# A two-layer kernel on eight cores: first-layer transfers reordered, distance strips regrouped over two buffers, table making moved beside later MLP products

## The chip, the cores and the metric

The program runs on all 8 NeuronCores of one Trainium2 chip, one image of the batch on each core, with no exchange between cores. The time is the device time in microseconds (us) of the slowest core. The kernel before took 1231.26 us (median of three runs, 1226.61 to 1237.46). The profile is of one execution.

## What is computed

`x` is [8, 56, 56, 128]. Layer 0 is a spectral block. It makes two views of the image, one along the height and one along the width, each [448 rows, 896 samples], and puts both through the same branch:

```python
freq = rfft(z)                                  # 449 bins
mask = abs(high) >= param                       # the bins from 225 on
rec  = irfft(concat([low, high * mask]))[..., ::2]
branch = z + rec @ mlp_w.T                      # 896 x 448 weights
```

With `c = x @ mlp_c_w.T` and two small products of the branches' means, `a` and `b`, its output is `h1 * b + w1 * a + c * (a + b)`.

Layer 1 is attention over the 3136 tokens of an image with 8 heads of 16 channels, a bias on every score that depends on the distance |dh| + |dw| of the two tokens, an output projection, the residual and a layer norm:

```python
scores = q @ k.T / sqrt(16) + spatial_bias[:, 0][dist]
out = layernorm(softmax(scores) @ v @ wo + bo + x) * gamma + beta
```

## The kernel before

**Two blocks.** `front` (line 65) computes layer 0 and the tables of the distance bias. `layer1` (line 522) computes the rest, and starts when every engine is through with `front`. In each block the five engines have instruction streams of their own, written out by hand in a fixed order, and wait for each other only by semaphores. No planner puts the order together: an engine whose next instruction waits holds everything behind it.

**TensorE in `front`.** First come two small products that make the plane of biases by distance (`plane`, lines 289 and 291). Then `forward` (L215), the transform of the height view and of the width view, 64 matmuls. Then `recover(0)` (L230), the inverse transform of the height branch, whose result VectorE adds and subtracts into `rec` (L450). Then for the height branch (r = 0) eight products `grow(0, i)` with the 896 x 448 weights in `mlp_t` (L245, 4 matmuls each; the profile counts each float32 matmul as two instructions, so x8), a `mix(i)` ahead of each (L271: a chunk of the image by `chan_plus`, the channel matrix plus the identity; the eighth is L275, a product of the sums of x), and three `turn` transposes (L259) after the fifth product. Then `recover(1)`, four more turns, and the same for the width branch (r = 1) without mixes, with `reweight` (L284, L285) at its end. The first instruction of TensorE in `layer1` is L1022.

**ScalarE** copies each product of `grow` out of its PSUM bank (L345), each mix into `x_t` (L353), and rounds the strips of the distance table to half precision (`tables`, L362). Product n of `grow` waits until the copies of product n - 2 are done; mix m waits until mix m - 2 is copied. ScalarE also starts the load of the width branch's weights into `mlp_t` after product (0, 7).

**VectorE** separates the bins (`part`), masks them (`mask(r)`, L425 to L438), makes `chan_plus` (L495), sums x over rows and columns (L497, L498, which need the whole of x; ScalarE's mix copies write over x, so they wait for the sums), makes the low half of each strip (L481, two instructions a strip, semaphore `strip_split`), and takes in the turns (L462, L466, L470).

**GpSimd** copies the high half of each strip into `bias` (L196) and starts the transfers that carry each group's part over to the other partitions (L201).

**The strips.** The plane is written to memory eight times with shifted rows (`planes_scratch`, L148), and read back as 13 strips of 8 x 104 elements per partition (`near`, L519 in `load_strips`). One call of `load_strips` issues 16 transfers, each for 8 partitions. `near` holds three strips; the strips come in groups of three (and a last of one), a group's load waiting on `strip_split` until the strips before it have been used. `FIRST_TABLES` (strips 0 to 2) are made by ScalarE ahead of all mixes and products and by VectorE after the sums of x; `TABLES_BEFORE_PRODUCT` puts strips 3, 4 and 5 ahead of the copies of product (0, 0), and the others later.

**SyncE's queue** issues, in order: the small inputs, z_h, the transform matrices, thresholds, z_w, `inv`; the eight plane writes; a wait for them; the load of group 0; the height branch's weights (`mlp_t`), the identity, x, the channel matrix; then groups 1 and 2 (each behind its wait), the weights of layer 1, and groups 3 and 4.

Of the kernel before, what the change touches and what calls it, by code (L numbers as in the profile page):

```python
# [19 lines left out]
KT = 112  # L20
# [8 lines left out]
BW = 8  # L29
# [35 lines left out]
def front(nc, a, w, scr):  # L65
# [4 lines left out]
    STRIPS = 3  # L70
    GROUPS_OF_STRIPS = [range(r, min(r + STRIPS, NR)) for r in range(0, NR, STRIPS)]
    with ExitStack() as ctx:
# [14 lines left out]
        small = sb("small", [128, W + 3 * DIAG])  # L87
        near = sb("near", [128, STRIPS, STRIP + 8])
        quarter, mirror = small[0:H, 0:W], small[0:W, W:W + DIAG]
# [19 lines left out]
        quarter_in, plane_ready, plane_copied = sem("quarter_in"), sem("plane_ready"), sem("plane_copied")  # L109
        planes_kept, near_in = sem("planes_kept"), sem("near_in")  # L110
# [9 lines left out]
        near_rows = lambda r: near[:, r % STRIPS, 0:STRIP].rearrange("p (h s w) -> p s h w", s=NR, w=BW)  # L120
        block_rows = lambda t: t.rearrange("p s (h w) -> p s h w", w=BW)
# [7 lines left out]
        def _(sp):  # L129
# [22 lines left out]
            sp.dma_start(mlp_t[:], a["mlp_h1_t"].rearrange("(k p) c -> p k c", p=KT)).then_inc(mlp_in[0], 16)  # L152
            sp.dma_start(w["ident"][:], a["ident"]).then_inc(small_in, 16)
            sp.dma_start(w["x_t"][:], a["x_t"]).then_inc(xt_in, 16)
            sp.dma_start(w["chan_t"][:], a["mlp_c_t"]).then_inc(small_in, 16)
# [18 lines left out]

            for strips in GROUPS_OF_STRIPS[3:]:
                sp.wait_ge(strip_split, 2 * strips[0])
                load_strips(sp, scr, near, strips, near_in)
            sp.wait_ge(weights_in, (10 + HEADS) * 16)
# [25 lines left out]
        def _(pe):  # L204
# [93 lines left out]
            for what, i in order(0)[0]:  # L298
                if what == "grow":
                    mix(i)  # L300
                do[what](0, i)
# [11 lines left out]
        def _(act):  # L313
# [44 lines left out]
            def tables(strips):  # L358

                for r in strips:  # L360
                    act.wait_ge(near_in, (r // STRIPS + 1) * 2 * BW * 16)
                    nc.scalar.copy(block_rows(w["max_bias"][:, r]), near_rows(r)).then_inc(strip_rounded, 1)  # L362
# [8 lines left out]
            for r in range(2):  # L371
                if r == 0:
                    recover(0)
                    square(1)
                    tables(FIRST_TABLES)
                else:
                    recover(1)
                for i in range(8):
                    tables(TABLES_BEFORE_PRODUCT.get((r, i), ()))
                    if r == 0:  # L380
                        mix(i)
# [12 lines left out]
        def _(dve):  # L394
# [97 lines left out]
            recover(0)  # L492
            mask(1)
            dve.wait_ge(small_in, 32)
# [3 lines left out]
            nc.vector.tensor_reduce(w["reweight"][:, 1, :], w["x_t"][:].rearrange("c (h w) -> c h w", w=W), AX.X, ALU.add).then_inc(x_summed, 1)  # L498
            tables(FIRST_TABLES)
            for r in range(2):  # L500
# [10 lines left out]
def load_strips(eng, scr, near, strips, done):  # L511
# [3 lines left out]
    for half in range(2):  # L515
        for ih in range(BW):
            p0 = ih // 4 * BT + half * 32 + ih % 4 * BW
            src = bass.AP(t.tensor, t.offset + (strips[0] * BW + BW - 1 - ih) * SPAN, [[DIAG * SPAN, BW], [STRIP, len(strips)], [1, STRIP]])
            eng.dma_start(near[p0:p0 + BW, 0:len(strips), 0:STRIP], src).then_inc(done, 16)  # L519

# [824 lines left out]
```

## Time and profile before

| | us |
|---|---|
| median of three runs | 1231.26 (1226.61 to 1237.46) |
| the profiled execution, its own time | 1228.74 |
| its span, slowest core (core 5) | 1226.8 |
| spans of the eight cores | 1216.3 to 1226.8 |
| TensorE busy | 1115.6 (91% of the span) |
| VectorE busy | 951.4 (78%) |
| ScalarE busy | 716.1 (58%) |
| GpSimd busy | 122.0 (10%) |

The span runs from the first to the last instruction of a core. On core 5 `front` takes the first 196.6 us of it. The 40 slices of the page show TensorE busy in nine tenths or more of every slice from the eighth on, while it is idle for much of the third and fourth. Times in the rows are counted from the span's start. In a row of a timeline an idle time in square brackets is the idle time of the engine just before it, with what ended it.

### The profile page before, as it was taken

The numbers are of one execution on the slowest core, as the hardware profiler recorded it, in microseconds if no ns is written. First come the engines' busy times: TensorE is split into PE (matmuls) and PEld (weight loads), VectorE is DVE, ScalarE is ACT, GpSimd is POOL, SyncE is SP. The second block draws the span as 40 slices with busy tenths as digits, with TensorE's granted clock in tenths as the row PEclk, the third lists the DMA queues.
The fourth block names the chain that finished last, engine by engine and source line by source line (L and its number), as shares of the span: only waits on it lengthen the run. The fifth ranks groups of instructions, "written<-read, shape, count | busy, mean of one in ns | idle before, by whom it ended". The sixth has DMA issues, their size and how long they took to land.

```text
span 1226.8 us, 60134 instructions; the slowest of 8 cores (1216.3 to 1226.8 us)
## 1 busy us (share of the span) xinstructions
PE 1115.6 (91%) x25627; PEld 463.4 (38%) x25627; DVE 951.4 (78%) x3136; ACT 716.1 (58%) x1521; POOL 122.0 (10%) x121
## 2 busy tenths in 40 slices
PE   8335896999999999999999999999999999999995
PEld 4112443344434343434343333334343433434332
DVE  4753546999989898989888898988888888888213
ACT  2203222315767676767777776766666767666772
POOL 1032225400000000000000000000101010010210
PEclk9666777999999999999999999999999999999997
DMA  7723522630000000000000000000000001000000
GB/s 176 148 46 72 117 66 71 188 89 3 4 12 12 12 12 12 12 12 12 12 12 5 18 4 19 5 20 4 19 12 19 12 3 27 4 19 3 19 11 9
DMA packets 34288, 40.87 MB, mean 33 GB/s; under 512 B 8625, under 2 KB 30406, under 8 KB 33894
## 3 DMA queue, kind: packets, MB, share of 16 engines
q1 hardware_dynamic: 32534, 32.52, 11.3%
q8 instruction: 203, 3.33, 1.1%
q0 software_dynamic: 736, 2.77, 1.1%
q10 hardware_dynamic: 752, 1.74, 0.6%
q14 instruction: 63, 0.52, 0.1%
HBM read 25.66 MB, written 8.58 MB: 28 GB/s over the span
## 4 chain that ended last, share of the span: by engine, by line
PE 74%; DVE 4%; issue 4%; ACT 2%; POOL 0%; ACTq 0%; DVEq 0%
PE l_ps L982 25%; PE l_ps L905 14%; PE l_ps L920 10%; PE l_ps L945 10%; PE l_ps L933 10%; PE l_ps L1019 1%; DVE neg_max L1141 1%; ACT branch_rows L1095 1%; DVE summed L1129 1%; PE l_ps L993 1%; PE l_ps L1008 1%; PE l_ps L1012 1%; ACT ctx_raw L1103 1%; PE l_ps L1009 1%; DVE partial L1129 1%
## 5 line engine op out<-in xcount | busy, mean ns | idle before, releaser
L1129 DVE CUSTOM_DVE_ANT_0 summed<-l_ps,max_bias 128x448 f16<-128x448 f32 x1372 | 789.6, 622 | 90.4 <-PE l_ps L905 86.5
L1095 ACT ACTIVATE branch_rows<-l_ps 128x448 f32<-128x448 f32 x1372 | 641.3, 548 | 273.3 <-PE l_ps L945 272.8
L982 PE MATMUL l_ps<-branch_rows,v 128*32 128x448 f32 x2800 | 335.7, 551 | 10.4 <-ACT ctx_raw L1103 10.2
L905 PE MATMUL l_ps<-ks,qs 64*32 64x448 f16 x5488 | 276.3, 355 | 9.2 <-DVE partial L1129 9.1
L920 PE MATMUL l_ps<-bias,id 64*32 64x448 f16 x5488 | 257.8, 350 | 5.9 <-ACT branch_rows L1095 5.8
L945 PE MATMUL l_ps<-neg_rows,pick 64*32 64x448 f16 x5488 | 260.9, 349 | 0.0
L933 PE MATMUL l_ps<-qs,ks 64*32 64x448 f16 x5488 | 257.8, 349 | 0.0
L905 PEld LDWEIGHTS l_ps<-ks,qs 64*32 64x32 f16 x5488 | 107.3, 90 | 303.0 <-DVE partial L1129 246.8
L1129 DVE DVE_READ_ACCUMULATOR2_ANT partial<- 128x1 f32 x1372 | 113.9, 83 | 0.0
L982 PEld LDWEIGHTS l_ps<-branch_rows,v 128*32 128x32 f32 x2800 | 55.3, 108 | 141.6 <-ACT branch_rows L1095 105.7
L920 PEld LDWEIGHTS l_ps<-bias,id 64*32 64x32 f16 x5488 | 80.3, 91 | 65.3 <-ACT branch_rows L1095 41.7
L933 PEld LDWEIGHTS l_ps<-qs,ks 64*32 64x32 f16 x5488 | 81.0, 92 | 40.8 <-issue 0.6
L945 PEld LDWEIGHTS l_ps<-neg_rows,pick 64*32 64x32 f16 x5488 | 81.8, 93 | 28.9 <-issue 1.1
L481 DVE TENSOR_TENSOR bias<-near,max_bias 32x832 f16<-32x832 f32 x26 | 33.2, 1279 | 46.5 <-ACT max_bias L362 45.8
L245 PE MATMUL front_ps<-mlp_t,dft 112*120 112x448 f32 x128 | 67.6, 692 | 1.5 <-ACT samples L345 1.5
L833 POOL TENSOR_TENSOR ctx<-ctx_raw,recip 128x448 f32<-128x448 f32 x7 | 8.0, 1142 | 511.3 <-DMA recip<-inverse_scratch 511.3
L271 PE MATMUL front_ps<-x_t_sb,chan_plus 128*128 128x448 f32 x14 | 9.3, 754 | 46.2 <-ACT x_t_sb L353 28.7
L362 ACT CAST max_bias<-near 128x832 f16<-128x832 f32 x13 | 11.1, 883 | 65.1 <-DMA near<-planes_scratch 65.1
L196 POOL COPY bias<-max_bias 32x832 f16<-32x832 f16 x26 | 33.6, 1293 | 107.6 <-DVE bias L481 106.5
L245 PEld LDWEIGHTS front_ps<-mlp_t,dft 112*120 112x120 f32 x128 | 29.7, 235 | 36.4 <-issue 33.7
L845 POOL TENSOR_SCALAR res<-res,moments,newton 128x128 f32<-128x128 f32 x24 | 18.7, 792 | 211.7 <-DVE newton L1225 211.7
L1192 DVE COPY res<-l_ps 128x512 f32<-128x512 f32 x7 | 4.8, 692 | 44.9 <-PE l_ps L1012 44.9
(127 smaller groups left out, 518.1 us busy)
## 6 DMA issues: line engine op xcount, KB each, us to landing
stacks_scratch<-ctx SPq DMA_DIRECT2D x28, 224.0 KB, 2.6
near<-planes_scratch SPq DMA_DIRECT2D x64, 78.0 KB
qs<-stacks_scratch SPq DMA_DIRECT2D x28, 112.0 KB, 3.0
recip<-inverse_scratch SPq DMA_DIRECT2D x52, 56.0 KB, 2.1
bias<-bias POOLq DMA_DIRECT2D x8, 312.0 KB, 7.7
samples<-in_z_h SPq DMA_DIRECT2D x4, 392.0 KB, 7.1
samples<-in_z_w SPq DMA_DIRECT2D x4, 392.0 KB, 12.6
mlp_t<-in_mlp_h_t SPq DMA_DIRECT2D x1, 1568.0 KB, 19.3
```

The source lines that it names most:

```text
L196: nc.gpsimd.tensor_copy(w["bias"][rows, within, r], w["max_bias"][rows, r]).then_inc(high_copied, 1)
L245: last = nc.tensor.matmul(ps[0:GP + W, IB + n % 2, 0:HALF], rec[:, k, pair * 2 * GP:pair * 2 * GP + GP + W], mlp_t[:, k, hf * HALF:(hf + 1 ...
L481: nc.vector.tensor_tensor(block_rows(w["bias"][rows, within, r]), near_rows(r)[rows], block_rows(w["max_bias"][rows, r]), ALU.subtract).th ...
L845: last = nc.gpsimd.tensor_scalar(res[:, u, :], res[:, u, :], moments[:, u, 0:1], newton[:, 0, u:u + 1], ALU.subtract, ALU.mult)
L905: last = nc.tensor.matmul(ps[32 * quarter:32 * quarter + 32, bank, 0:CH], qs[n % XB][part, pair, first:first + 32], ks[g][part, pair, keys ...
L920: nc.tensor.matmul(ps[32 * quarter:32 * quarter + 32, bank_of(unit), 0:CH], id64[half_of(j), j % 2 * 32:j % 2 * 32 + 32], w["bias"][half_o ...
L933: nc.tensor.matmul(ps[32 * quarter:32 * quarter + 32, bank_of(unit), 0:CH], ks[g][half_of(j), pair, first:first + 32], qs[n % XB][half_of( ...
L945: last = nc.tensor.matmul(ps[32 * quarter:32 * quarter + 32, bank_of(unit), 0:CH], pick[half_of(j), head, :], neg_rows[n % 2][half_of(j), ...
L982: last = nc.tensor.matmul(ps[32 * j:32 * j + 32, CB, 0:CH], v[:, v0:v0 + 32], p[unit % PB][:], start=t == 0, stop=t == KTILES - 1, skip_gr ...
L993: last = nc.tensor.matmul(ps[:, bank, 0:CH], (wq, wk)[what - SIDE_Q][:], strip(0, CH), start=True, stop=True)
L1095: nc.scalar.activation(p[unit % PB][:], ps[:, bank_of(unit), 0:CH], ACT.Exp).then_inc(exp_done, 1)
L1129: nc.vector.tensor_tensor_reduce(summed[unit % 2][:], ps[:, AB + unit % MAXIMA, 0:CH], bias.rearrange("p s t -> p (s t)"), 1.0, LOWEST, AL ...
```

## The change

Five things change, all in `front`. The height branch's weights are issued ahead of the plane writes, and the identity, the channel matrix and x after those writes and ahead of the wait for them. The strips come in five groups, of 3, 2, 3, 2 and 3, by turns in `near` and in a second buffer laid over `y[0]` (which `recover(0)` reads, hence a wait on `rec_ready` ahead of group 1), and each row of a group is read as one contiguous piece. The tables of a strip are made beside products (0, 5) to (1, 7), none ahead of the first product. The mixes, one before each product until now, start before product (0, 2). VectorE does the sums of x ahead of `mask(1)` where they came after it.

```diff
-    GROUPS_OF_STRIPS = [range(r, min(r + STRIPS, NR)) for r in range(0, NR, STRIPS)]
+    GROUPS_OF_STRIPS = [(0, 1, 2), (3, 4), (5, 6, 7), (8, 9), (10, 11, 12)]
...
-        near = sb("near", [128, STRIPS, STRIP + 8])
+        near = sb("near", [128, STRIPS, STRIP])
...
-        FIRST_TABLES = (0, 1, 2)
-        TABLES_BEFORE_PRODUCT = {(0, 0): (3, 4, 5), (0, 5): (6,), (0, 6): (7,), (0, 7): (8,),
-                                 (1, 1): (9,), (1, 2): (10,), (1, 3): (11,), (1, 7): (12,)}
+        TABLES_BEFORE_PRODUCT = {(0, 5): (0, 1), (0, 6): (2,), (0, 7): (3, 4), (1, 1): (5,), (1, 2): (6, 7), (1, 3): (8,),
+                                 (1, 4): (9,), (1, 5): (10,), (1, 6): (11,), (1, 7): (12,)}
+        MIX_BEFORE_PRODUCT = {2: (0,), 3: (1,), 4: (2, 3), 5: (4,), 6: (5,), 7: (6, 7)}
+        second_near = y[0][:].rearrange("p i c -> p (i c)")[:, 0:2 * STRIP].rearrange("p (s c) -> p s c", s=2)
+        buffer_of = lambda g: second_near if g % 2 else near
...
             sp.dma_start(inv[:], a["inv"]).then_inc(inv_in, 16)
+            sp.dma_start(mlp_t[:], a["mlp_h1_t"].rearrange("(k p) c -> p k c", p=KT)).then_inc(mlp_in[0], 16)
             sp.wait_ge(plane_copied, 2)
             for iw in range(BW):
                 sp.dma_start(scr["planes"][iw], plane[:, BW - 1 - iw:BW - 1 - iw + SPAN]).then_inc(planes_kept, 16)
+            sp.dma_start(w["ident"][:], a["ident"]).then_inc(small_in, 16)
+            sp.dma_start(w["chan_t"][:], a["mlp_c_t"]).then_inc(small_in, 16)
+            sp.dma_start(w["x_t"][:], a["x_t"]).then_inc(xt_in, 16)
             sp.wait_ge(planes_kept, BW * 16)
-            load_strips(sp, scr, near, GROUPS_OF_STRIPS[0], near_in)
-            sp.dma_start(mlp_t[:], ...)  # and ident, x_t, chan_t
-            for strips in GROUPS_OF_STRIPS[1:3]:
-                sp.wait_ge(strip_split, 2 * strips[0])
-                load_strips(sp, scr, near, strips, near_in)
+            for g in range(3):
+                if g == 1:
+                    sp.wait_ge(rec_ready, 4)
+                if g == 2:
+                    sp.wait_ge(strip_split, 2 * 3)
+                load_strips(sp, scr, buffer_of(g), GROUPS_OF_STRIPS[g], near_in[g % 2])
...                                             # the weights of layer 1, as before
-            for strips in GROUPS_OF_STRIPS[3:]:
-                sp.wait_ge(strip_split, 2 * strips[0])
+            for g in (3, 4):
+                sp.wait_ge(strip_split, 2 * GROUPS_OF_STRIPS[g - 1][0])
+                load_strips(sp, scr, buffer_of(g), GROUPS_OF_STRIPS[g], near_in[g % 2])
...
             recover(0)                          # VectorE
-            mask(1)
             ...                                 # chan_plus, then the two sums of x
-            tables(FIRST_TABLES)
+            mask(1)
...
-            src = bass.AP(t.tensor, ..., [[DIAG * SPAN, BW], [STRIP, len(strips)], [1, STRIP]])
-            eng.dma_start(near[p0:p0 + BW, 0:len(strips), 0:STRIP], src).then_inc(done, 16)
+            src = bass.AP(t.tensor, ..., [[DIAG * SPAN, BW], [1, len(strips) * STRIP]])
+            eng.dma_start(near[p0:p0 + BW, 0:len(strips), :].rearrange("p s i -> p (s i)"), src).then_inc(done, 16)
```

On ScalarE and TensorE `mix(i)` before each product becomes the mixes of `MIX_BEFORE_PRODUCT`, and `tables(FIRST_TABLES)` ahead of ScalarE's loop is gone.

## Rows read from the trace of the kernel before

**Rows 1.** Span and mean granted TensorE clock of two cores.

```profile
core 0: 1218.5 us, clock 0.962
core 5: 1226.8 us, clock 0.949
```

**Rows 2.** Timeline of core 0, TensorE, first of layer 1 (start, duration, instruction).

```profile
187.82 0.59 PE L1022 MATMUL l_ps<-wo_all,bv 128*1 128x128 f32 x2 [0.56 <-PEq L72]
```

**Rows 3.** Waits of core 5, first 320 us: total, times, longest.

```profile
PE front_ps L271 <- ACT x_t_sb L353: 28.7, 1, 28.7
PE front_ps L271 <- DVE chan_plus L495: 17.5, 1, 17.5
```

**Rows 4.** Timeline of core 5, TensorE (all later groups are core 5).

```profile
64.03 1.83 PE L271 MATMUL front_ps<-x_t_sb,chan_plus 128*128 128x448 f32 x2 [17.53 <-DVE chan_plus L495]
65.65 5.55 PE L245 MATMUL front_ps<-mlp_t,dft 112*120 112x448 f32 x8
...
104.50 1.86 PE L271 MATMUL front_ps<-x_t_sb,chan_plus 128*128 128x448 f32 x2 [28.70 <-ACT x_t_sb L353]
...
110.39 1.09 PE L271 MATMUL front_ps<-x_t_sb,chan_plus 128*128 128x448 f32 x2
111.31 3.85 PE L245 MATMUL front_ps<-mlp_t,dft 112*120 112x448 f32 x8
...
119.69 1.29 PE L259 MATMUL front_ps<-ident_sb,samples 56*128 56x56 f32 x16
...
121.91 1.21 PE L271 MATMUL front_ps<-x_t_sb,chan_plus 128*128 128x448 f32 x2
...
138.52 7.63 PE L230 MATMUL front_ps<-y,inv 64*112 64x448 f32 x32
...
151.17 12.93 PE L245 MATMUL front_ps<-mlp_t,dft 112*120 112x448 f32 x24
165.06 7.60 PE L245 MATMUL front_ps<-mlp_t,dft 112*120 112x448 f32 x16 [0.97 <-ACT samples L345]
...
196.58 0.59 PE L1022 MATMUL l_ps<-wo_all,bv 128*1 128x128 f32 x2 [0.56 <-PEq L72]
```

**Rows 5.** Timeline, VectorE: recover(0), mask(1), channel matrix, first sum, first splits.

```profile
47.12 1.16 DVE L450 TENSOR_TENSOR dft<-front_ps,other 112x448 f32<-112x448 f32 x2 [0.90 <-ACT other L334]
48.55 0.62 DVE L425 TENSOR_TENSOR minus<-minus 128x448 f32<-128x448 f32 x1 [0.27 <-ACT plus L325]
...
54.34 1.15 DVE L438 TENSOR_TENSOR y<-y,plus 128x448 f32<-128x448 f32 x2
63.59 0.29 DVE L495 TENSOR_TENSOR chan_plus<-chan_t,ident_sb 128x128 f32<-128x128 f32 x1 [8.10 <-DMA chan_t<-in_mlp_c_t]
63.80 5.99 DVE L497 TENSOR_REDUCE reweight<-x_t_sb 128x56 f32<-128x3136 f32 x1
...
73.15 7.96 DVE L481 TENSOR_TENSOR bias<-near,max_bias 32x832 f16<-32x832 f32 x6
```

**Rows 6.** Timeline, ScalarE: rounding of the strips of groups 1 and 3.

```profile
101.56 2.46 ACT L362 CAST max_bias<-near 128x832 f16<-128x832 f32 x3 [45.54 <-DMA near<-planes_scratch]
...
162.93 0.88 ACT L362 CAST max_bias<-near 128x832 f16<-128x832 f32 x1 [5.07 <-DMA near<-planes_scratch]
```

**Rows 7.** Timeline, SyncE's queue: issue of transfers (start, duration with waits between).

```profile
12.36 16.28 SPq L148 DMA_DIRECT2D planes_scratch<-small  x8
33.06 7.29 SPq L519 DMA_DIRECT2D near<-planes_scratch  x16
...
81.14 37.98 SPq L519 DMA_DIRECT2D near<-planes_scratch  x32
```

**Rows 8.** Stretches: busy PE, PEld, DVE, ACT, POOL; then clock, DMA share, GB/s.

```profile
52.00:56.00 4.00, 0.00 (x0) 0.00 (x0) 3.46 (x7) 2.44 (x3) 0.00 (x0) 0.50 1.04 271
...
96.00:100.00 4.00, 0.00 (x0) 0.00 (x0) 0.00 (x0) 0.00 (x0) 0.00 (x0) 0.50 0.51 89
...
112.00:116.00 4.00, 4.00 (x10) 1.83 (x9) 0.00 (x0) 1.02 (x3) 2.00 (x4) 0.81 0.74 126
```

More of the change, by code:

```diff
@@ L109, in front @@
         quarter_in, plane_ready, plane_copied = sem("quarter_in"), sem("plane_ready"), sem("plane_copied")
-        planes_kept, near_in = sem("planes_kept"), sem("near_in")
+        planes_kept, near_in = sem("planes_kept"), [sem(f"near_in{place}") for place in range(2)]
         strip_rounded, strip_split, high_copied = sem("strip_rounded"), sem("strip_split"), sem("high_copied")
         block = ctx.enter_context(nc.Block())
-        FIRST_TABLES = (0, 1, 2)
         class_bank = lambda e, im: (2, 4, 0, 6)[e] + im
         rec_bank = lambda r, it: (RB, (IB, MB)[r])[it]
-        TABLES_BEFORE_PRODUCT = {(0, 0): (3, 4, 5), (0, 5): (6,), (0, 6): (7,), (0, 7): (8,),
-                                 (1, 1): (9,), (1, 2): (10,), (1, 3): (11,), (1, 7): (12,)}
-        near_rows = lambda r: near[:, r % STRIPS, 0:STRIP].rearrange("p (h s w) -> p s h w", s=NR, w=BW)
+        TABLES_BEFORE_PRODUCT = {(0, 5): (0, 1), (0, 6): (2,), (0, 7): (3, 4), (1, 1): (5,), (1, 2): (6, 7), (1, 3): (8,),
+                                 (1, 4): (9,), (1, 5): (10,), (1, 6): (11,), (1, 7): (12,)}
+        MIX_BEFORE_PRODUCT = {2: (0,), 3: (1,), 4: (2, 3), 5: (4,), 6: (5,), 7: (6, 7)}
+        second_near = y[0][:].rearrange("p i c -> p (i c)")[:, 0:2 * STRIP].rearrange("p (s c) -> p s c", s=2)
+        group_of = {r: g for g, strips in enumerate(GROUPS_OF_STRIPS) for r in strips}
+        buffer_of = lambda g: second_near if g % 2 else near
+        near_rows = lambda r: buffer_of(group_of[r])[:, r - GROUPS_OF_STRIPS[group_of[r]][0], 0:STRIP].rearrange("p (h s w) -> p s h w", s=NR, w=BW)
         block_rows = lambda t: t.rearrange("p s (h w) -> p s h w", w=BW)
@@ L173, in _ @@
                     sp.dma_start(w["wo"][32 * j:32 * j + DK, g, :], a["L1_conv_wo"][h * DK:(h + 1) * DK, :]).then_inc(weights_in, 16)
-            for strips in GROUPS_OF_STRIPS[3:]:
-                sp.wait_ge(strip_split, 2 * strips[0])
-                load_strips(sp, scr, near, strips, near_in)
+            for g in (3, 4):
+                sp.wait_ge(strip_split, 2 * GROUPS_OF_STRIPS[g - 1][0])
+                load_strips(sp, scr, buffer_of(g), GROUPS_OF_STRIPS[g], near_in[g % 2])
             sp.wait_ge(weights_in, (10 + HEADS) * 16)
@@ L299, in _ @@
                 if what == "grow":
-                    mix(i)
+                    for m in MIX_BEFORE_PRODUCT.get(i, ()):
+                        mix(m)
                 do[what](0, i)
@@ L360, in tables @@
                 for r in strips:
-                    act.wait_ge(near_in, (r // STRIPS + 1) * 2 * BW * 16)
+                    g = group_of[r]
+                    act.wait_ge(near_in[g % 2], (g // 2 + 1) * 2 * BW * 16)
                     nc.scalar.copy(block_rows(w["max_bias"][:, r]), near_rows(r)).then_inc(strip_rounded, 1)
@@ L379, in _ @@
                     tables(TABLES_BEFORE_PRODUCT.get((r, i), ()))
-                    if r == 0:
-                        mix(i)
+                    for m in MIX_BEFORE_PRODUCT.get(i, ()) if r == 0 else ():
+                        mix(m)
                     grow(r, i)
@@ L517, in load_strips @@
             p0 = ih // 4 * BT + half * 32 + ih % 4 * BW
-            src = bass.AP(t.tensor, t.offset + (strips[0] * BW + BW - 1 - ih) * SPAN, [[DIAG * SPAN, BW], [STRIP, len(strips)], [1, STRIP]])
-            eng.dma_start(near[p0:p0 + BW, 0:len(strips), 0:STRIP], src).then_inc(done, 16)
+            src = bass.AP(t.tensor, t.offset + (strips[0] * BW + BW - 1 - ih) * SPAN, [[DIAG * SPAN, BW], [1, len(strips) * STRIP]])
+            eng.dma_start(near[p0:p0 + BW, 0:len(strips), :].rearrange("p s i -> p (s i)"), src).then_inc(done, 16)
 def layer1(nc, a, w, scr, out):
```

5 lines of the change are left out of this document (removed).

## The prediction, as put on record before the changed kernel ran

> **What bounds the kernel now.** I read the spans of the cores first, then the start of layer 1 on two of them, then the waits, and last the timelines of the engines in `front`. Core 0 ends 8.3 us before core 5 [rows 1]; its layer 1 begins at 187.82 us [rows 2], core 5's at 196.58 [rows 4]. What follows takes 1030.7 us on the one and 1030.2 us on the other. So layer 1 is a constant here, and a microsecond gained in `front` on the slowest core is one gained at the end. The list of waits names the two large holes of TensorE: 17.5 us for `chan_plus` and 28.7 us for a copy of a mix [rows 3]. The timeline shows what stands behind them. The first mix waits until 64.03 [rows 4], because the channel matrix lands at about 63.6 [rows 5]: its load is issued behind the plane writes, the wait for them and group 0. The second hole ends at 104.50 [rows 4]. ScalarE is not busy in it, it is held at the rounding of strip 3 until group 1 has landed, at 101.56 [rows 6], and the mix copies stand behind that in its stream. Group 1 could be issued only at 81.14 [rows 7], when VectorE had split strips 0 to 2, which it began at 73.15 after the sums of x [rows 5]. So one buffer makes a ring: sums, split, load, round, and only then the products.
>
> **Start of the products.** `recover(0)` is untouched, and VectorE has `rec` ready at 47.12 + 1.16 = 48.3 [rows 5]. Product (0, 0) needs that and the height weights, and has no mix ahead of it any more. The weights are 112 x 4 x 3584 bytes, 1.6 MB; at the 271 GB/s of large rows [rows 8] that is 5.9 us, at the 89 GB/s of the strips alone [rows 8] 18 us. They stand right behind `inv`, whose issue ends where the plane issues start, 12.36 [rows 7], and those issues, stretched over 16.28 us for eight, show the queue backed up to 28.64. So the weights lie in at about 35 (at worst 47), before 48.3 in either case. The product starts at 48.3, where it started at 65.65 [rows 4].
>
> **What the height branch costs without holes.** Product: 3.85 us, the first after a gap 5.55. Mix: 111.31 - 110.39 = 0.92. Three turns: 121.91 - 119.69 = 2.2 [all rows 4]. Sum: 5.55 + 7 x 3.85 + 7 x 0.92 + 0.5 for the eighth mix + 2.2 = 41.6. `recover(1)` then starts at 48.3 + 41.6 = 89.9, where it started at 138.52 [rows 4]: **48.6 us less**.
>
> That holds if nothing else arrives late. I walked the engines through it:
> - *x and the channel matrix.* The plane writes were done at 33.06 [rows 7]; with 5.9 us of weights ahead, 39.0 (at worst 51). x, also 1.6 MB, is issued at about 36 and takes 5.9, on some engines behind the last plane rows: about 47 (at worst 51 + 18 = 69). The sums take 73.15 - 63.80 = 9.4 [rows 5], so end at 58 after `rec` at 48.3. ScalarE copies mix 0 after them, then product (0, 2), which ends at 62.5. Product (0, 4), due at 69, waits for that copy. So x may land as late as 57 at no cost; at 69 it costs 11.
> - *`mask(1)`*, 48.55 to 55.5 [rows 5], moves behind the sums, to 58 to 65. Its results are wanted by `recover(1)` at 89.9, and VectorE's next work is the turns at 72.2: covered by 7 us, and each us by which x comes later than 56 is then taken from the turns.
> - *Group 0.* 16 transfers of 8 x 9984 bytes are 1.28 MB: 14.4 us at 89 GB/s [rows 8], and 81.14 to 101.56 = 20.4 us measured with the other traffic [rows 6, 7]. Issued at 39 behind x it lands by 65 even at the longer value; ScalarE wants it after product (0, 4), at 74. Group 1 (two thirds, 13.6 us) is issued behind it, its wait on `recover(0)` long over, and is there by 79, wanted at 86.
> - *ScalarE* rounds a strip in 101.56's 2.46 / 3 = 0.8 to 0.9 us [rows 6], two at a time beside a product of 3.85: covered. *VectorE* splits a strip in 7.96 / 3 = 2.7 us [rows 5]: 8 for strips 0 to 2 and 5.3 for 3 and 4 between the turns (to 78) and `rec` for the width (wanted about 94): covered by 3. GpSimd does the same strips, beside VectorE, and none of `front` waits for it.
>
> **The width branch.** From `recover(1)` to product (1, 0) it was 151.17 - 138.52 = 12.65 us, recovery, turns and the landing of the new weights together. I keep it: product (1, 0) at 102.6. From there to layer 1 it was 196.58 - 151.17 = 45.4, of which 0.97 was a wait for a copy held up by a strip [rows 4, 6]; 44.4 stay, layer 1 starts at **147.0**. Strips in this branch:
> - Group 2 is issued when strips 0 to 2 are split, at about 86, there by 107; wanted at 109, behind the copy of (1, 0).
> - Group 3 stands in SyncE's queue behind 18 issues of layer 1's weights, 18 x 7.29 / 16 = 8.2 us [rows 7]: issued at about 102, there by 116, wanted at 117.
> - Group 4 waits for the split of strips 5 to 7, about 117. ScalarE reaches strip 10 at 124, but TensorE misses the copy behind it only at product (1, 7), at 134.3, so it may land until 132.3. At 14.4 us it lands at 131.4, at 20.4 at 137.4. **0 to 5 us**; I take 0, because this load meets less traffic than group 1 did and its rows are three times as long.
>
> How long rows fare no row shows. Bounds: the same 89 GB/s as now, or half of 271 (136 GB/s, 9.4 us), since the strips alone keep a share of 0.51 of the engines busy [rows 8]. The Trainium skill (DMA: Bandwidth & Descriptors, Why a DMA increments its semaphore by 16 and not by 1) has a transfer run on as many engines as divide its slowest dimension, which is 8 rows here; by this rule, with which the 0.51 agrees, joining the pieces doesn't bring in the other eight, and the estimate stays at 9.4 us or more.
>
> **Sum.** 48.6 + 1.0 = 49.6 us. Span 1226.8 - 49.6 = 1177.2; the execution's own time 1228.74 - 49.6 = 1179.1. The median of the runs is 2.5 us above that execution: 1231.26 - 49.6 = 1181.7, said as **1181**. Cores that stand at full clock there save the same holes and end sooner than core 5.
>
> **Rivals.**
> - *A, the last group is late.* For it: 20.4 us was measured, and the slack is 15. +5: 1186, with small gaps of the same kind at groups 2 and 3 up to 1188.
> - *B, x is late.* Plane writes, weights and x share the queue, and issue is already held back there [rows 7]. x at 69 costs 11: 1192. Against: it needs the slow bound for both.
> - *C, a higher clock.* Beside the products the row says 0.81, between the two levels of 1.2 and 2.4 GHz, and 0.50 where TensorE sat idle [rows 8]. At the full level a product takes 3.85 x 0.81 = 3.1, and sixteen give back 12: 1169. For it: core 0 has the higher mean [rows 1]. Fewer holes also mean fewer stretches at the low level. The Trainium skill (TensorE: Matmul & The Clock Gate, Seeing it yourself) names a limiter that takes a die to 13/16 once three of its cores run dense matmuls. By this rule C stays away and the other die would join, as all cores now multiply at once; 0.81 agrees with it on core 5, and core 5's sum has it in already.
> - *D, the second hole only moves.* If the two buffers don't break the ring (strips 3 and 4 held, with the mixes 6 and 7 and the copy of (0, 7) behind them on ScalarE), only the first hole goes: 65.65 - 48.3 = 17.3, 1214. Against: group 1's wait ends at about 46, not on a split.
> - *E, slower than before: long rows are slow.* ScalarE waits for each group in order, with products behind. If a group of three took T, group 0 would cost T - 35, group 2 T - 23 and group 4 T - 15. The 49.6 are gone at T = 41, and at 46 it is 65, so 1247. T is twice what was measured for the same bytes in shorter pieces; nothing in the rows speaks for that.
>
> **Numbers.** Forecast (1174 to 1185) 0.58; A 0.14; B 0.08; C 0.13; D 0.04; E 0.02; 0.01 for anything near 1231. About 1%, 12 us, is what a measurement of this kernel can tell from no change. The range takes in A, B and most of C: 1168 to 1196. Faster: all but E and that rest, 0.97; same 0.01; slower 0.02.
>
> **What would show it.** Product (0, 0) at 48 with the mixes from 57 on; no wait of TensorE on `chan_plus` or on a mix copy over 2 us; the three strip roundings not waiting before strip 10; `recover(1)` at 90 and layer 1 at 147 on core 5; 1030 us after it. A late x shows as a wait before L497 past 57, a late group as ScalarE waiting before L362, and the clock in the row of that stretch. The forecast is wrong if what follows L1022 isn't 1030 us, or if the landing of the width weights (12.65) grows beside groups 2 and 3.

## The result: faster by 2.7%, some two thirds of the forecast gain

| | before | changed |
|---|---|---|
| median of the runs shown with the result | 1233.36 (4 runs, 1226.61 to 1237.46) | 1198.70 (4 runs, 1195.98 to 1205.38) |
| ratio, 95% interval | | 0.973 [0.967, 0.979] |
| profiled execution, own time | 1228.74 | 1205.38 |
| its slowest core and span | core 5, 1226.8 | core 3, 1203.5 |
| layer 1 starts on that core | 196.58 [rows 4] | 171.92 |

The forecast was 1181 with a range of 1168 to 1196, so the result lies 2.7 us above the range. The sign was right. The median is 17.7 us above the forecast; between the two medians lies a gain of 34.7 us, where 49.6 were forecast. In some executions the cores of one die run at a lower clock throughout and take much longer; all times here are of executions without that.

The profiled execution is the longest of the four. A later repeat of the same kernel took 1197.98 (1196.77 to 1198.90), ratio 0.975 [0.972, 0.977]. I read the profiled execution first and use the repeat to separate what is common to both. Spans and granted clocks:

```profile
core 0: 1191.0 us, clock 0.972
...
core 2: 1200.5 us, clock 0.958
core 3: 1203.5 us, clock 0.953
...
core 7: 1184.0 us, clock 0.975
```

TensorE on core 3 (start, duration, instruction, idle time before it and what ended it):

```profile
48.32 8.91 PE L246 MATMUL front_ps<-mlp_t,dft 112*120 112x448 f32 x16 [1.86 <-issue]
57.06 1.09 PE L272 MATMUL front_ps<-x_t_sb,chan_plus 128*128 128x448 f32 x2
...
88.34 7.63 PE L231 MATMUL front_ps<-y,inv 64*112 64x448 f32 x32
...
100.00 0.73 PE L260 MATMUL front_ps<-ident_sb,samples 56*128 56x56 f32 x8 [0.84 <-DVE branch_rows L464]
117.32 20.07 PE L246 MATMUL front_ps<-mlp_t,dft 112*120 112x448 f32 x40 [16.59 <-issue]
137.32 1.29 PE L260 MATMUL front_ps<-ident_sb,samples 56*128 56x56 f32 x16
...
156.86 5.91 PE L246 MATMUL front_ps<-mlp_t,dft 112*120 112x448 f32 x8 [7.43 <-ACT samples L347]
...
171.92 0.58 PE L1023 MATMUL l_ps<-wo_all,bv 128*1 128x128 f32 x2 [0.56 <-PEq L72]
```

Both holes of before [rows 3] are gone, and `recover(1)` starts at 88.34 for a forecast 89.9. Two new holes stand in the width branch: 16.59 us before product (1, 0) and 7.43 before (1, 7). The first is marked "issue", a wait for which the profile shows no releaser. ScalarE shows both causes:

```profile
88.46 0.40 ACTq L387 DMA_DIRECT2D mlp_t<-in_mlp_w_t  x1
...
122.72 1.08 ACT L347 COPY samples<-front_ps 56x448 f32<-56x448 f32 x2 [26.14 <-PE front_ps L246]
...
154.73 0.88 ACT L365 CAST max_bias<-near 128x832 f16<-128x832 f32 x1 [16.23 <-DMA near<-planes_scratch]
```

The width weights are issued at 88.46, and the product that needs them starts 28.9 us later. ScalarE then waits for strip 10 until 154.73, with the copies of two products behind it. The list of transfers (kind, count, size of one, us from issue to landing) gives the weights' landing on core 3:

```profile
mlp_t<-in_mlp_w_t ACTq DMA_DIRECT2D x1, 1568.0 KB, 28.6
```

In the kernel before, the same transfer took 9.7 us on core 0, 11.7 on core 3, and on core 5:

```profile
mlp_t<-in_mlp_w_t ACTq DMA_DIRECT2D x1, 1568.0 KB, 12.1
```

It was not quite alone there: a strip group followed it by 2.5 to 7 us. On core 6, where that group followed by 2.5 us, the weights took 14.3 us, the longest of the eight cores, and TensorE waited 3.22 us for them. On core 5 the group came 4.4 us behind, when 331 of the weights' 448 rows had already started. Over the cores it was 9.7 to 14.3 us before, 19.0 to 28.6 in the changed kernel's profile and 19.3 to 24.5 in the repeat. SyncE's queue shows what is new: group 2 goes out 3 us ahead of the weights.

```profile
39.93 8.35 SPq L520 DMA_DIRECT2D near<-planes_scratch  x16
48.33 7.45 SPq L520 DMA_DIRECT2D y<-planes_scratch  x16
85.45 8.76 SPq L520 DMA_DIRECT2D near<-planes_scratch  x16
...
115.01 7.38 SPq L520 DMA_DIRECT2D y<-planes_scratch  x16
133.16 7.47 SPq L520 DMA_DIRECT2D near<-planes_scratch  x16
```

Stretches of core 3 (busy time of PE, PEld, DVE, ACT, POOL; then granted clock, DMA share, GB/s):

```profile
96.00:100.00 4.00, 1.75 (x24) 1.52 (x23) 3.32 (x6) 0.53 (x1) 0.17 (x1) 0.81 1.05 219
112.00:116.00 4.00, 0.00 (x0) 0.00 (x0) 0.00 (x0) 0.00 (x0) 0.00 (x0) 0.50 0.56 121
...
148.00:152.00 4.00, 1.43 (x4) 0.31 (x2) 0.00 (x0) 0.00 (x0) 0.00 (x0) 0.80 0.51 109
```

From 96 on the DMA share is 1.05, so all 16 DMA engines are at work; from 112 on it is 0.56, as if about half of them were. The weights' 448 rows of 3584 bytes show the same: in the repeat, on core 3, 366 of them start in the first 8 us after 84 and the last 82 only between 92 and 104. Most of the transfer is as quick as before, and a tail of rows comes late. Group 2's 128 rows of 9984 bytes take a median 0.7 to 0.8 us each there, the weights' rows 0.22 to 0.29. The share of about one half while strips are loaded alone [rows 8] is what eight busy engines would give. The Trainium skill (DMA: Bandwidth & Descriptors, Why a DMA increments its semaphore by 16 and not by 1) puts a transfer issued from SyncE or ScalarE that runs on k engines on the lowest-numbered k; by this all strip transfers share the same eight, and the weights' share on those eight is the tail. The tail and the halved share agree with this, but the profile doesn't number the engines: which engine a row waits for is inferred here, not seen.

### The profile page after: what moved, and what is told of

Read it like the earlier page. It is cut to its first block, busy times and chain, and to the rows that moved or that the text cites. A ratio compares the mean times of both kernels' runs of the same rounds, so it can differ in the third digit from the quotient of the medians.

```text
span 1203.5 us, 60134 instructions; the slowest of 8 cores (1184.0 to 1203.5 us)
## 1 busy us (share of the span) xinstructions
PE 1113.5 (93%) x25627; PEld 462.8 (38%) x25627; DVE 951.5 (79%) x3136; ACT 716.5 (60%) x1521; POOL 121.7 (10%) x121
## 3 DMA queue, kind: packets, MB, share of 16 engines
q1 hardware_dynamic: 31510, 32.52, 10.8%
## 4 chain that ended last, share of the span: by engine, by line
PE 75%; DVE 4%; issue 4%; ACT 2%; POOL 0%; ACTq 0%; DVEq 0%
PE l_ps L983 25%; PE l_ps L906 14%; PE l_ps L921 11%; PE l_ps L946 10%; PE l_ps L934 10%; PE l_ps L1020 2%; DVE neg_max L1142 1%; ACT branch_rows L1096 1%; DVE summed L1130 1%; PE l_ps L994 1%; PE l_ps L1009 1%; PE l_ps L1013 1%; ACT ctx_raw L1104 1%; PE l_ps L1010 1%; DVE partial L1130 1%
## 5 line engine op out<-in xcount | busy, mean ns | idle before, releaser
L983 PE MATMUL l_ps<-branch_rows,v 128*32 128x448 f32 x2800 | 335.9, 551 | 10.4 <-ACT ctx_raw L1104 10.2
L921 PEld LDWEIGHTS l_ps<-bias,id 64*32 64x32 f16 x5488 | 79.9, 91 | 64.9 <-ACT branch_rows L1096 41.6
L347 ACT COPY samples<-front_ps 56x448 f32<-56x448 f32 x32 | 16.9, 527 | 59.6 <-PE front_ps L246 59.2
L483 DVE TENSOR_TENSOR bias<-near,max_bias 32x832 f16<-32x832 f32 x18 | 22.4, 1245 | 35.1 <-ACT max_bias L365 34.6
L1020 PE MATMUL l_ps<-max_bias 128*128 128x448 f16 x123 | 35.8, 395 | 2.2 <-DVE bo L1256 2.2
```

What stands on the lines that cost most here:

```text
L483: nc.vector.tensor_tensor(block_rows(w["bias"][rows, within, r]), near_rows(r)[rows], block_rows(w["max_bias"][rows, r]), ALU.subtract).th ...
L921: nc.tensor.matmul(ps[32 * quarter:32 * quarter + 32, bank_of(unit), 0:CH], id64[half_of(j), j % 2 * 32:j % 2 * 32 + 32], w["bias"][half_o ...
L983: last = nc.tensor.matmul(ps[32 * j:32 * j + 32, CB, 0:CH], v[:, v0:v0 + 32], p[unit % PB][:], start=t == 0, stop=t == KTILES - 1, skip_gr ...
L1020: nc.tensor.matmul(ps[:, CB, 0:CH], w["max_bias"][:, 0, 0:2, :].rearrange("p s t -> p (s t)"), w["max_bias"][:, 0, 0:NB, :], start=True, s ...
```

## The experiments

The base is the changed kernel unless another is named. The kernel before was run beside each set (medians 1230.84, 1232.21, 1229.28 and 1234.20).

**The width weights in two halves**, the first half issued after product (0, 3):

```diff
+                    if (r, i) == (0, 3):   # ScalarE, after grow(0, 3)
+                        act.dma_start(mlp_t[:, :, 0:HALF], ...[:, :, 0:HALF]).then_inc(mlp_in[1], 16)
...
-                    act.dma_start(mlp_t[:], a["mlp_w1_t"]...).then_inc(mlp_in[1], 16)
+                    act.dma_start(mlp_t[:, :, HALF:DIM], ...[:, :, HALF:DIM]).then_inc(second_half_in, 16)
```

> The changed kernel with the width weights loaded in two halves, the first (the columns that products 0 to 3 use) issued after product (0, 3), when nothing else is on the queues, the second where the whole was. Every theory that puts the first 15 us of the miss on the landing of these weights: no wait ahead of product (1, 0), which starts at 100 to 104 on the slowest core instead of 117; some of it is given back at group 2 (landing at 105 to 114, wanted at about 108), and the wait for group 4 stays. Time 8 to 16 us below the changed kernel: 1183 to 1191. If the late weights only hid a late group 2, the gain is under 5 us.

Measured: 1190.62 and 1192.46 in two runs, too few for an interval, for 1183 to 1191 expected. Core 3:

```profile
94.72 10.98 PE L249 MATMUL front_ps<-mlp_t,dft 112*120 112x448 f32 x24
111.46 8.55 PE L249 MATMUL front_ps<-mlp_t,dft 112*120 112x448 f32 x16 [5.76 <-ACT samples L350]
...
142.37 5.45 PE L249 MATMUL front_ps<-mlp_t,dft 112*120 112x448 f32 x8 [8.29 <-ACT samples L350]
```

The wait before product (1, 0) is gone on every core (starts 91.3 to 95.3, where the repeat has 103 to 109), so the weights' landing was the first hole. The products run ahead into the strips: ScalarE now waits 5.1 to 8.5 us for strip 5, 2.3 to 4.6 for strip 8 and 15.4 to 19.7 for strip 10. Of 9 to 14 us of wait only 5.5 to 7.4 us of time are saved (1197.98, the repeat, less 1192.46 and 1190.62).

**Group 2 behind the weights**: group 2's load waits on `mlp_in[1]`.

```diff
                     sp.wait_ge(strip_split, 2 * 3)
+                    sp.wait_ge(mlp_in[1], 16)
```

> The changed kernel with group 2's load held until the width weights have landed. T1 and T2 both: the weights' load then meets only the crossings, product (1, 0) comes 6 to 12 us sooner (before on the slowest core: 117), and group 2 lands at about 112 to 118, so that ScalarE waits for strip 5 there and part is given back. If the crossings are what slows the weights, product (1, 0) gains under 4 us. T3 has nothing to say on the weights, but expects group 2 at 8 us once GpSimd's copies are over.

Measured: 1196.53, ratio 0.973 [0.971, 0.975]. The weights land in 8.5 to 10.6 us and product (1, 0) starts at 92.3 to 98.0 with no wait. Core 3:

```profile
92.33 11.35 PE L247 MATMUL front_ps<-mlp_t,dft 112*120 112x448 f32 x24
```

So it is group 2 that holds the weights up. But group 2 itself lands at 106 to 114, and TensorE waits for ScalarE behind strips 5 and 8 (up to 9.3 us) and strip 10 (up to 8.9): of the time, 1.5 us are kept.

**Rows in pieces of 3328 bytes again**, as before the change:

```diff
-            src = bass.AP(..., [[DIAG * SPAN, BW], [1, len(strips) * STRIP]])
+            src = bass.AP(..., [[DIAG * SPAN, BW], [STRIP, len(strips)], [1, STRIP]])
```

> The changed kernel with one part undone: the rows of a group are read as two or three pieces of 3328 bytes again, into strips 3360 bytes apart. In the changed kernel product (1, 0) waits 8 to 17 us for the width weights after the last turn. Theory T1 (an engine takes the rows of its queues by turns, so rows three times as long take three times the share beside the width weights): the wait falls to 0 to 4 us, group 2 lands no sooner, and the front ends 8 to 12 us sooner. Theory T2 (it is the amount of traffic that now falls together: group 2 and two crossings instead of one beside the weights): the wait stays at 8 us or more, and so does the end of the front within 3 us. Theory T3 (GpSimd's copies and VectorE's splits slow the writes of the strips): as T2, with groups 2 and 4 still taking 20 us and more while 0, 1 and 3 take 8.

Measured: 1193.33, ratio 0.970 [0.968, 0.972], against 0.975 [0.972, 0.977] for the changed kernel's repeat in another set: the long rows brought nothing. The weights land in 16.0 to 20.2 us, for 19.3 to 24.5, and the wait before product (1, 0) is 4.8 to 8.8 us, for 8.6 to 13.9. That is more than T1's 0 to 4 us, so T1 has only part of it. Strip 10 is as late as it was (ScalarE waits 17.6 to 20.2). So the long rows lengthen the weights' tail by some 4 us, and do not set how fast a group lands.

**Crossings last**: GpSimd's transfers that carry `bias` to the other partitions all go out after the last group.

```diff
-            for strips in GROUPS_OF_STRIPS:
-                ... copies; the group's two crossings
+            for strips in GROUPS_OF_STRIPS:
+                ... copies
+            for strips in GROUPS_OF_STRIPS:
+                ... the two crossings
```

> The changed kernel with all ten crossing transfers of the bias table issued by GpSimd after its last copy, none of them beside the loads. T2: product (1, 0) waits 4 to 8 us less for the width weights, and group 4 lands 4 to 8 us sooner. T1: product (1, 0) gains under 4 us, as the long rows of group 2 are still there. T3: group 4 still starts at 1.0 us a row while GpSimd copies. The end of the front may pay some us for GpSimd's later end.

Measured: 1202.66, ratio 0.977 [0.974, 0.979]. From its first issue to the rounding of its first strip, group 4 takes 16.6 to 19.3 us, for 21.0 to 23.7 in the repeat, and TensorE's stall behind it shrinks to 1.8 to 4.7. The wait before product (1, 0) is 6.6 to 14.5 us, median 8.4, for a median of 11.4. The crossings at the end then hold up layer 1 by 8.7 us on core 3. They are about a fifth of group 4's length (4 of 22 us), and most of it stays without them.

**One buffer** (groups of three in `near` alone, each waiting for the split of the one before):

```diff
-    GROUPS_OF_STRIPS = [(0, 1, 2), (3, 4), (5, 6, 7), (8, 9), (10, 11, 12)]
+    GROUPS_OF_STRIPS = [(0, 1, 2), (3, 4, 5), (6, 7, 8), (9, 10, 11), (12,)]
-        buffer_of = lambda g: second_near if g % 2 else near
+        buffer_of = lambda g: near
...
```

The waits ahead of each load, not printed here, change with it.

> The changed kernel with the two buffers undone: groups of three strips in one buffer, each load behind the split of the group before; everything else stays, the tables beside the same products. Prediction's rival D as a mechanism: group 1 is issued at 84 and lands at 95 to 104, so ScalarE waits 10 us and more at strip 3 with mixes 6 and 7 behind it, and recover(1) starts at 96 to 106 instead of 80 to 89. If the second buffer is what removes that hole, the time is 8 to 20 us above the changed kernel. If moving the tables was enough, recover(1) stays under 90 and the time within 4 us.

Measured: 1249.13, ratio 1.013 [1.009, 1.018]: 1.3% above the kernel before and 51 us above the changed kernel, where 8 to 20 were expected. ScalarE on core 3:

```profile
107.51 0.89 ACT L363 CAST max_bias<-near 128x832 f16<-128x832 f32 x1 [22.28 <-DMA near<-planes_scratch]
...
151.85 1.67 ACT L363 CAST max_bias<-near 128x832 f16<-128x832 f32 x2 [17.78 <-DMA near<-planes_scratch]
182.31 0.89 ACT L363 CAST max_bias<-near 128x832 f16<-128x832 f32 x1 [25.79 <-DMA near<-planes_scratch]
207.68 0.89 ACT L363 CAST max_bias<-near 128x832 f16<-128x832 f32 x1 [9.61 <-DMA near<-planes_scratch]
```

Without the second buffer each group is a stall of ScalarE. With the tables at their new places the gain of the change hangs on that buffer. Two buffers with the tables at their old places were not run.

**Loads only**, on the kernel before: the height weights ahead of the plane writes, x and the channel matrix ahead of the wait for them, `mask(1)` behind the sums and the first splits; groups, tables and mixes as before.

```diff
+            sp.dma_start(mlp_t[:], ...mlp_h1_t...)   # ahead of the plane writes
+            ident, chan_t, x_t                        # ahead of the wait for them
             sp.wait_ge(planes_kept, BW * 16)
```

> The kernel before with only the order of the first loads changed (height weights ahead of the plane writes, identity, channel matrix and x ahead of the wait for them) and VectorE's mask(1) behind the sums and the first splits; mixes, tables and buffer as before. The prediction's first hole goes and its second stays: mix 0 at 48 instead of 64, the wait for strip 3 still 25 to 30 us, time 12 to 17 us below the kernel before. If the two holes are one (the second only moves up with the first), the same; if the second shrinks too, more than 20.

Measured: 1217.84, ratio 0.988 [0.983, 0.993]. The first hole goes and the second stays:

```profile
86.98 1.86 PE L270 MATMUL front_ps<-x_t_sb,chan_plus 128*128 128x448 f32 x2 [27.87 <-ACT x_t_sb L352]
```

Over the cores this hole is 27.1 to 31.6 us, for 27.4 to 32.4 in before; of the first hole 2.1 to 3.6 us are left. Of the 35 us that the change gains, about 14 are the order of loads. The other 20 come with the rest of the change: second buffer, places of the tables and mixes. The runs don't separate these from each other, except that without the buffer they turn into a loss.

**Copies last**: GpSimd copies nothing into `bias` until all strips are split.

```diff
+            pool.wait_ge(strip_split, 2 * NR)
             for strips in GROUPS_OF_STRIPS:
                 for r in strips:
-                    pool.wait_ge(strip_split, 2 * (r + 1))
```

> The changed kernel with GpSimd copying no strip until VectorE has split all of them, so none of its copies and crossings runs beside a load of strips. The end is later for it (26 copies of 1.3 us and the crossings stand ahead of GpSimd's work for layer 1). T3 (its copies slow the strips): group 2 and group 4 land within 8 to 12 us of their first issue, as group 0 does, and a row of group 4 takes about 0.4 us instead of 1.0. If VectorE's splits do it alone, the rows are slow only while these run, 6 us, and the groups take 12 to 15 us. If it is neither (the address, the other cores, the width weights), group 4 still takes 15 us and more.

Measured in a single run: 1214.82, with layer 1 at 176 to 184 since copies and crossings end late (26.8 us of wait on core 3). Rows of group 4 still take 0.83 to 1.1 us, and from its first issue to the rounding it is 15 to 19 us, with the crossings away too. Copies by GpSimd are not what makes the rows slow.

**Halves and earlier strips**: the halves, and each strip's table one or two products earlier.

```diff
+        TABLES_BEFORE_PRODUCT = {(0, 2): (0,), (0, 3): (1,), (0, 4): (2,), (0, 6): (3,), (0, 7): (4,), (1, 0): (5, 6, 7),
+                                 (1, 2): (8,), (1, 3): (9,), (1, 6): (10,), (1, 7): (11, 12)}
```

> The kernel with the width weights in two halves, and the strips' tables moved: 0, 1 and 2 beside products (0, 2) to (0, 4), where VectorE is idle for 8 us ahead of the first turn, 3 and 4 beside (0, 6) and (0, 7), 5 to 7 ahead of the copy of (1, 0), 8 and 9 beside (1, 2) and (1, 3), 10 to 12 beside (1, 6) and (1, 7). If the remaining stalls are set by when a group's load can be issued (group 2 at 72 instead of 84, group 4 at about 104 instead of 115 to 121): ScalarE's waits at strips 5 and 8 fall under 2 us, the one at strip 10 to under 6, and the front ends 6 to 12 us before that of the version with the halves alone (150 to 160): 1176 to 1184. If the loads are slow because GpSimd's copies run beside them, group 2 gets no sooner than 90 and the gain is under 5 us.

Measured: 1192.22, ratio 0.968 [0.965, 0.970], for 1176 to 1184 expected. Group 2 is issued at 72 to 75, as expected, and lands at 92 to 97. No stall over 2 us is left before a width product, since the stall for strip 10 now stands behind the last of them. ScalarE waits 6.1 to 11.3 us for this strip, and TensorE 4.1 to 10.8 us ahead of the last turns; on core 3:

```profile
139.07 1.93 PE L263 MATMUL front_ps<-ident_sb,samples 56*128 56x56 f32 x16 [9.37 <-ACT samples L350]
```

Layer 1 starts at 150.0 to 153.7, but on half the cores 5 to 7 us are given back after it: what follows takes 1037.5 us on core 6 and 1028.9 on core 2. Stretch of core 6, then of core 2:

```profile
200.00:240.00 40.00, 39.11 (x362) 15.56 (x360) 35.19 (x128) 6.02 (x18) 2.08 (x2) 0.81 0.32 82
```

```profile
200.00:240.00 40.00, 38.62 (x455) 16.36 (x462) 37.98 (x140) 7.99 (x23) 1.04 (x1) 1.00 0.29 68
```

With the same share of busy time, TensorE gets through 362 matmuls at 0.81 where the other core does 455 at full clock.

**The changed kernel again**, unaltered, as the measure for the third set.

> The changed kernel as it is, once more, beside the other runs of this group. Product (1, 0) starts 17 to 29 us after recover(1) on every core, group 4 takes 19 to 21 us, ratio to the kernel before 0.967 to 0.979. On cores where the granted clock is 0.81 in the height branch the products take 3.85 us, elsewhere 3.2.

Measured: 1197.98, as told above. All its cores start layer 1 at 159.7 to 162.9. Between 60 and 80 us every core reads a granted clock of 1.00, TensorE busy 19.69 of 20 us, and a product takes 3.18 us.

**Groups of two**: halves and earlier strips, in six groups of 3, 2, 2, 2, 2 and 2. Some tables move with them: 5 and 6 stand before the copy of (1, 0), 7 before (1, 1), 9 to 12 before (1, 4) to (1, 7), one each.

```diff
-    GROUPS_OF_STRIPS = [(0, 1, 2), (3, 4), (5, 6, 7), (8, 9), (10, 11, 12)]
+    GROUPS_OF_STRIPS = [(0, 1, 2), (3, 4), (5, 6), (7, 8), (9, 10), (11, 12)]
```

> The version with halved weights and earlier tables, with the strips in six groups (3, 2, 2, 2, 2, 2) by turns in the two buffers. In the changed kernel the groups of two landed in 8 to 9 us, those of three behind the first in 19 to 28. If the size of a group (its rows of 6656 instead of 9984 bytes) sets the speed, every group of two lands in 7 to 10 us, no wait of ScalarE before strips 5 to 12 is over 2 us, and the front ends 4 to 8 us before that with groups of three: 1180 to 1188. If it is the buffer (the groups in the first buffer are the slow ones), the third and fifth group still take 13 us and more (two thirds of 20), and ScalarE waits there. Where the granted clock stays at 0.81 into layer 1, up to 7 us of it are given back.

Measured: 1184.44 (1182.61 to 1186.03), ratio 0.964 [0.961, 0.967], the lowest time of all versions. Layer 1 starts at 143.9 to 148.8, about where the forecast had put it (147.0). Core 3:

```profile
100.23 18.25 PE L249 MATMUL front_ps<-mlp_t,dft 112*120 112x448 f32 x40
...
126.38 1.07 PE L263 MATMUL front_ps<-ident_sb,samples 56*128 56x56 f32 x8 [6.77 <-DVE branch_rows L473]
127.38 12.31 PE L249 MATMUL front_ps<-mlp_t,dft 112*120 112x448 f32 x24
```

One hole of 6.77 us is left here (3.8 to 8.7 over the cores), behind VectorE, whose turn stands behind the split of strip 9. The idea that groups of three are slow by their size falls: the groups of two that go into `near` still take 14 to 16 us (strips 5 and 6) and 11 to 15 us (9 and 10) for the 7 to 10 expected, their rows a median 0.48 to 0.63 us for strips 5 and 6, while strips 7 and 8, into `y[0]`, have 0.26 to 0.35 us. That looked like the buffer, which the last run tests.

**One source**: every group reads the rows of strips 0 to 2, so that the bias tables hold other values.

```diff
-            src = bass.AP(t.tensor, t.offset + (strips[0] * BW + BW - 1 - ih) * SPAN, ...)
+            src = bass.AP(t.tensor, t.offset + (BW - 1 - ih) * SPAN, ...)
```

> The changed kernel with every group read from the rows of the first one (strips 0 to 2, or 0 and 1), into its own place; the bias tables hold other values for it. If the place in memory from which a group is read sets its speed, groups 2 and 4 come at the speed of group 0, 8 to 12 us, and ScalarE's wait at strip 10 falls under 8 us. If not, group 4 takes 19 to 21 us as before.

Measured in a single run: 1197.07, ScalarE waiting 15.8 to 20.4 us for strip 10. Where the rows lie in memory is not what makes group 4 slow.

**Buffers exchanged**: groups of two, with strips 5 and 6 in `y[0]`, 7 and 8 in `near`, 9 and 10 in `y[1]`.

```diff
-        buffer_of = lambda g: second_near if g % 2 else near
+        buffer_of = lambda g: (near, in_y[0], in_y[0], near, in_y[1], in_y[0])[g]
...
```

The waits and semaphores of the loads, not printed here, change with it.

> The best version so far (weights in two halves, earlier strips, groups of 3, 2, 2, 2, 2 and 2), with the places of the groups exchanged: strips 0 to 2 in near, 3 and 4 in y[0], 5 and 6 in y[0], 7 and 8 in near, 9 and 10 in y[1] (free after recover(1)), 11 and 12 in y[0]. Every load into near after the first has been slow so far (128 rows of 9984 bytes at 0.7 to 1.1 us each, of 6656 bytes at 0.4 to 0.6 us), every load into y[0] ahead of 110 us fast (6656 bytes at 0.255 to 0.35 us). Theory P, it is the place: the load of strips 5 and 6, now into y[0], takes 0.25 to 0.35 us a row and lands some 8 us after its first issue, that of 7 and 8, now into near, takes 0.5 us or more a row and over 10 us. Theory M, it is the moment (the traffic and the other cores at that time): strips 5 and 6 keep 0.45 to 0.6 us a row, strips 7 and 8 keep about 0.3. Group 2 can be issued only once strips 3 and 4 are split, some 6 us later than before, so by P it lands at about 89 and by M at about 94. Time: 1184.4 again within 4 us by either; 1178 to 1182 if the third place, which lets strips 9 and 10 start with no wait for a split, also saves the 3 to 8 us for which ScalarE waited at strip 9.

Measured: 1189.41, ratio 0.964 [0.960, 0.968]. ScalarE on core 3:

```profile
106.00 1.67 ACT L371 CAST max_bias<-y 128x832 f16<-128x832 f32 x2 [10.51 <-DMA y<-planes_scratch]
119.12 0.88 ACT L371 CAST max_bias<-near 128x832 f16<-128x832 f32 x1 [10.47 <-DMA near<-planes_scratch]
```

Strips 5 and 6 are issued into `y[0]` at 88.76, 14.5 us later than in groups of two, because they wait for the split of strips 3 and 4. The second half of the width weights goes out at 88.72, beside them. Their rows take a median 0.39 to 0.63 us over the cores and they land at 103 to 108, for 89 by theory P and 94 by M. Strips 7 and 8, now into `near`, take 0.25 to 0.35 us a row on cores 0, 4, 6 and 7 and 0.42 to 0.62 on the others. So theory P falls from both sides: a load into `y[0]` was slow and one into `near` fast. M isn't shown either: the load between 94 and 104 us was fast in groups of two, and here one between 89 and 105 was slow. What makes these rows slow stays open.

## Why the prediction was right and where it failed

Core 3 of the profiled execution against the prediction's steps:

| step | forecast | measured |
|---|---|---|
| product (0, 0); mixes from | 48.3; 57 | 48.32; 57.06 |
| sums of x end; `mask(1)` ends | 58; 65 | 57.65; 64.5 |
| `recover(1)` | 89.9 | 88.34 |
| `recover(1)` to product (1, 0) | 12.65 | 28.98 |
| product (1, 0) to layer 1 | 44.4 | 54.60 |
| from there to the end | 1030.2 | 1031.6 |
| span | 1177.2 | 1203.5 |

The four misses are -1.6, +16.3, +10.2 and +1.4, together the 26.3 us between forecast span and measured span.

- **Start of the products and height branch: right.** The two holes went, x and group 0 came in time, and the splits were covered. That 41.6 us became 40.0 is the first product, which needs no 5.55 us [rows 4] with only a short gap ahead.
- **The width weights' landing: the step that failed.** "12.65, I keep it" carried over a transfer that a strip group had followed only by 2.5 to 7 us, when most of its rows had started on core 5. Core 6 of before, with 14.3 us and a wait of 3.22, was a sign of the price. The same text puts the issue of group 2 at about 86, 3 us from the issue of the weights, and names this in its last sentence as what would make it wrong, but gives it no price and no rival. It cost 16.3 us here, and 7 to 12 on the cores of the repeat, whose stretch from `recover(1)` to the product is 19.6 to 24.9 us. Shown by removal twice: without group 2 beside them, or with half of them fetched early, the wait is zero.
- **Groups 2 and 3 came late too, and it hardly showed.** Group 2 was to be there by 107; on core 3 it was issued at 85.45 and its last row ended at 113.6, 28 us for some 21, hidden behind the weights. Group 3's issue was forecast for 102 and came at 115.01. On core 3 no wait came of it; in the repeat ScalarE waited up to 3.6 us at strip 8, and on two cores 1.0 to 2.5 at strip 5.
- **Group 4: right mechanism (rival A), wrong size.** I took 0 of "0 to 5", arguing that this load meets less traffic and has longer rows. From its issue to the rounding it took 20.5 to 22.1 us over the cores of this execution, 21.6 on core 3, and 21.0 to 23.7 in the repeat: at or just above the upper bound of 20.4. TensorE's stall was 7.43 us, and the product behind it took 5.91 for 3.85 us, with the granted clock at 0.50 from 154 to 162, after the stall. The other 0.7 us of the 10.2 are waits among the last turns.
- **Long rows.** The bound of 9.4 us, "half of 271", is near what group 0 took (8.7 to 10.9 us from first row to last in this execution, 8.2 to 15.5 in the repeat), and was never approached by groups 2 and 4. With short rows group 4 was as late as with long ones.
- **Rival C, in part, and hidden by the two misses.** At the full clock (2.4 GHz) a product takes 3.18 us, as C said (3.1). In the repeat every core has it in the height branch, and `recover(1)` starts at 81 to 84, some 6 us ahead of the forecast. Core 6 there: -6.1 to `recover(1)`, +12.2 to product (1, 0), +9.7 to layer 1, which starts at 162.76 for 147.0. So on the repeat's cores the two misses cost some 20 to 22 us, and the clock hid 6 of them. Each stall also lowers the clock behind it: (1, 7) takes 4.9 to 6.3 us.
- **Rivals B, D and E** stayed away. The one-buffer run shows what slow groups cost when no load can start ahead of its strips: 1249.13. That E had said 1247 is a coincidence, as it gets there by another route.

**What stays open.** On core 3 group 4 loads at about 65 GB/s (1.28 MB in 19.7 us) and group 2 at about 47 (the same bytes in 27.2), their rows at 0.7 to 1.1 us for 9984 bytes, while the rows of groups 1 and 3 take 0.26 and 0.28 us for 6656 bytes (0.25 to 0.5 over the cores). Row length, the crossings (about 4 of 22 us), GpSimd's copies, the rows' place in memory, the size of the groups and the buffer's place have each been changed, and none of them is the cause. Nor does it need busy engines beside it: in before group 1 took 20.4 us for the same bytes, and with every other engine idle from 96 to 100 the core moved 89 GB/s [rows 8]. Whether the other cores' loads are what slows them was not tried.

## What to carry to other kernels

When a load is moved earlier, list every transfer that will now be in flight with it. A duration from issue to landing belongs to its company: the same 1568 KB took 8.5 to 10.6 us alone, 9.7 to 14.3 with a strip group close behind, and 19.0 to 28.6 with one issued just ahead. Most of its rows were as quick as ever, and a few came last, which is what shared engines would do. A stall taken away on one engine only counts as far as the next late transfer: two fixes of the 9 to 14 us hole kept 1.5 us and 5.5 to 7.4 us, and the rest came only when the strips' loads were moved ahead and cut smaller too.

## What was unexpected on the chip

**The clock of 0.81 comes in pairs of cores, and can stay.** Cores 2 and 3 read 0.81 from 53 to 100 us in the changed kernel's profile, and again from 180 until 207, while cores 0 and 1 of the same die, like cores 4 to 7, read 1.00 from 60 to 80. It is a large part of why the profiled execution is the longest of its four: cores 2 and 3 start `recover(1)` at 88.6 and 88.3, the others at 80.2 to 84.5. With halves and earlier strips it was cores 0, 1, 6 and 7 (mean 0.956 to 0.958), and it lasted into layer 1 until 240 to 248 us, costing 5 to 7 us. Other executions of that version had other pairs, and one had all eight cores at 0.956 to 0.958. With groups of two no core had it. The Trainium skill (TensorE: Matmul & The Clock Gate, Seeing it yourself) has a limiter take a whole die to 13/16 once a third core of it starts dense matmuls. The level agrees with 0.81, the grouping does not. In the repeat all eight cores stood at 1.00 between 60 and 80 us with TensorE busy 19.69 of 20 us, where this rule would hold them back. Here the measurement decides: half of a die can be held back while the rest runs at full clock with the same work, and all of it can run free. Which of these an execution gets, no run here shows a way to tell.
